# Two small weight products at other places in TensorE's order, one product fewer in the fine stage, and another throwaway tile

**Trace summary.** One profiled execution on the slowest core, in us unless ns is written; L12 is line 12 of the kernel. 1 busy time (PEld: TensorE's weight loads), 2 busy tenths in 40 slices (PEclk: granted clock), 3 DMA queues, 4 the chain that ended last, 5 costly groups with the idle time before them and its releaser, 6 DMA issues.

```text
span 42.6 us, 749 instructions; the slowest of 8 cores (40.6 to 42.6 us)
## 1 busy us (share of the span) xinstructions
PE 35.2 (83%) x233; PEld 23.6 (55%) x233; DVE 21.0 (49%) x93; ACT 20.0 (47%) x60; POOL 8.4 (20%) x30
## 2 busy tenths in 40 slices
PE   0699959999899959997799987799698996899510
PEld 0232339881599837762777542772385755888100
DVE  1999387508996768466725033508311034900340
ACT  0985098910799600077153740042988218970000
POOL 4685701220599700002400000000000000000000
PEclk9999999999999999999999999999999999999999
DMA  0096306996859989989960000000000000000012
GB/s 0 20 192 33 133 0 156 387 314 175 171 149 333 356 262 361 385 277 338 346 246 23 0 0 0 0 0 0 0 0 0 0 0 0 8 15 0 0 53 70
DMA packets 1908, 5.11 MB, mean 120 GB/s; under 512 B 352, under 2 KB 1008, under 8 KB 1648
## 3 DMA queue, kind: packets, MB, share of 16 engines
q1 hardware_dynamic: 1760, 4.93, 39.7%
q10 hardware_dynamic: 144, 0.13, 0.9%
HBM read 4.93 MB, written 0.13 MB: 119 GB/s over the span
## 4 chain that ended last, share of the span: by engine, by line
PE 58%; DVE 15%; DMA 10%; ACT 6%; issue 5%; SPq 1%; DVEq 0%
DMA ct<-in_coupling_t 10%; PE psum L374 9%; PE psum L343 5%; PE psum L261 4%; PE psum L835 3%; PE psum L277 3%; PE psum L289 3%; PE psum L809 2%; PE psum L787 2%; PE psum L327 2%; PE psum L813 2%; PE psum L320 2%; PE psum L302 2%; PE psum L351 2%; PE psum L307 2%
## 5 line engine op out<-in xcount | busy, mean ns | idle before, releaser
L261 PE MATMUL psum<-stir 128*128 128x512 f16 x24 | 9.9, 499 | 1.5 <-DVE stir L648 1.5
L261 PEld LDWEIGHTS psum<-stir 128*128 128x128 f16 x24 | 3.0, 127 | 3.6 <-issue 1.6
L374 PE MATMUL psum<-w_dn,hid 128*128 128x256 f32 x16 | 3.7, 384 | 0.4 <-DVE hid L488 0.4
L374 PEld LDWEIGHTS psum<-w_dn,hid 128*128 128x128 f32 x16 | 3.0, 190 | 1.0 <-issue 0.6
L787 PE MATMUL psum<-wkt,wqt 128*128 128x256 f32 x8 | 2.3, 393 | 0.0
L343 PE MATMUL psum<-w_gu,head 128*32 128x256 f32 x32 | 1.9, 381 | 0.2 <-DVE head L478 0.2
L387 ACT ACTIVATE log_var<-mv,ln_eps 128x1 f32<-128x1 f32 x1 | 0.3, 295 | 3.8 <-DVE mv L432 3.8
L787 PE MATMUL psum<-wo_sb,wvt 128*128 128x256 f32 x8 | 2.1, 379 | 0.0
L491 DVE TENSOR_TENSOR y<-psum,x 128x256 f32<-128x256 f32 x1 | 0.4, 424 | 2.9 <-PE psum L374 2.9
L575 ACT ACT_TABLE_LOAD x1 | 1.3, 1283 | 1.2 <-PEq L1036 1.2
L426 ACT ACTIVATE sg<-psum 128x256 f32<-128x256 f32 x4 | 1.3, 381 | 1.1 <-PE psum L351 1.1
(11 more groups left out here) (211 smaller groups left out, 84.9 us busy)
## 6 DMA issues: line engine op xcount, KB each, us to landing
w_gu<-in_w_gate_up_t SPq DMA_DIRECT2D x1, 2048.0 KB, 11.3
w_dn<-in_w_down_t SPq DMA_DIRECT2D x1, 1024.0 KB, 14.2
ct<-in_coupling_t SPq DMA_DIRECT2D x1, 256.0 KB, 4.1
wqt<-in_wq_t SPq DMA_DIRECT2D x1, 256.0 KB, 3.0
wkt<-in_wk_t SPq DMA_DIRECT2D x1, 256.0 KB, 3.5
wvt<-in_wv_t SPq DMA_DIRECT2D x1, 256.0 KB, 3.8
wo_sb<-in_wo SPq DMA_DIRECT2D x1, 256.0 KB, 5.9
xf<-in_x_feat ACTq DMA_DIRECT2D x1, 128.0 KB, 2.5
```

The costliest lines, as they stand in the source:

```text
L261: mm(psum[:, to, :], stir[:, 0:P], stir[:, :], start=True, stop=True)
L374: last = mm(psum[:, Y_BANK, 0:N], hid[:, at, :], w_dn[:, at, :], start=(n == 0 and j == 0), stop=(n == len(GATED_OF) - 1 and j == HALF // ...
```

**Old kernel.**

| | us |
|---|---|
| time, median of 3 runs | 44.54 (44.10 to 44.86) |
| profiled execution, own time | 44.3 |
| its span, core 7, the slowest | 42.6 |
| spans of cores 0 to 7 | 40.8, 41.3, 40.6, 41.2, 41.1, 42.6, 40.8, 42.6 |
| TensorE matmul busy | 35.2 (83%), 233 instructions |
| VectorE busy | 21.0 (49%) |
| ScalarE busy | 20.0 (47%) |
| GpSimd busy | 8.4 (20%) |

**Reference program.**

```python
# a recurrence over the 128 tokens (256 oscillators, RK4 steps), coupled by tanh(q) @ coupling.T
r  = fhn(cond, cond, x, coupling, bias)
# causal attention, width 256
xn = layernorm(r) * gamma + beta
q, k, v = xn @ qkv[:, :256], xn @ qkv[:, 256:512], xn @ qkv[:, 512:]
x  = x + softmax(causal(q @ k.T / 16)) @ v @ o_proj + r
# second attention over the 256 features, head width 8; head 1 stands for all 16
q, k, v = x.T @ Wq[1], x.T @ Wk[1], x.T @ Wv[1]
s  = (q @ k.T) / sqrt(8) * cond + (1 - cond) * -1e30
h  = tile(softmax(s) * cond[:, None] @ v, 16) @ Wo          # (256, 128), then transposed
# gated feed-forward
x  = x + (silu(h.T @ Wg.T) * (h.T @ Wu.T)) @ Wd.T
```

**Change tried.**

- `a2`'s product goes from behind the product with `wvo` to behind the transposes of `xn`, in bank 7, and ScalarE copies it out before `ex` and not after `vo`.
- `spread`'s product goes from the same place to behind the scores of the second attention (bank 1), and ScalarE copies it out after `ext2`. The wait for `v2_done` goes ahead of it.
- In the fine stage VectorE adds `curb` and `less` of the second half into `comb`, and TensorE has one product for both; the first half keeps two. The product `coupled(0, 1)` goes behind the first half's last one.
- `stir` is 128 columns wide and no longer 512; the throwaway products read it four times over. Their numbers change: in the recurrence 7 to 8 at the start and 1 to 2 after the first box sums; in the tail those behind the transposes of `xn` go (1 to 0), and 3 become 2 behind the second scores.

```diff
--- before.py
+++ after.py
@@ -71,8 +71,8 @@
 P_FROM_1 = -P_SHIFT * (1.0 - EPS_P * STEP / 2 * BETA) * SHARE / P_TIMES
 CORNER = math.sqrt(DT / (12.0 * UNIT_C * COARSE))
 
-WARM = [7, 1, 3, 1]
-WARM_TAIL = [0, 1, 1, 1, 1, 1, 1, 3, 1, 1]
+WARM = [8, 1, 3, 2]
+WARM_TAIL = [0, 0, 1, 1, 1, 1, 1, 2, 1, 1]
 GUESS_DECAY = 0.25
 STAGES = 4
 
@@ -129,7 +129,7 @@
         ones = sb("ones", [P, 1])
         mid_ones, mid_less, mid_t = [sb(n, [P, M + 1]) for n in ("mid_ones", "mid_less", "mid_t")]
         keep_p = sb("keep_p", [P, NC, M + 2])
-        stir = sb("stir", [P, BANK], F16)
+        stir = sb("stir", [P, P], F16)
         next_p = sb("next_p", [P, T])
         first = sb("first", [P, T])
         fine_bias, coarse_bias, corner_bias = [sb(n, [P, 1]) for n in ("fine_bias", "coarse_bias", "corner_bias")]
@@ -175,6 +175,7 @@
         eadd = sb("eadd", [P, NC, M + 2])
         dq_turn = sb("dq_turn", [P, NC, M + 2], F16)
         turn_mid = sb("turn_mid", [P, NC, T], F16)
+        comb = sb("comb", [P, T])
         trace = sb("trace", [P, NC, T])
 
 
@@ -218,12 +219,12 @@
 
         names = ("ct_in cond_in xf_in qk_in vo_in xt_in hm_in w2_in gu_in dn_in out_done "
                  "zeroed consts diags id_done rows_done late_rows t_done np_done kept_done m3_done sel_done "
-                 "cond_done decay_done guess_done starts_done rate_done still_done d_16_done stir_done ramp_done late_diags turn_diag_done c_16_done c_16_act "
+                 "cond_done decay_done guess_done starts_done rate_done still_done d_16_done stir_done ramp_done late_diags turn_diag_done comb_done c_16_done c_16_act "
                  "cmid_done csq_done cth_done cp_done ccub_done cgrow_done cps_done cadd_done cq_done "
                  "fgrow_done fps_done fadd_done q_done q_sum_done th_done sq_done both_sq_done curb_done less_done "
                  "open_sq_done fall_done corner_done q_tok_psum q_tok_done grow_done res_psum radd_done dq_done "
                  "th_sq_done sech_done d_th_done d_p_done turn_psum eadd_done dq_turn_done turn_mid_done swing_done "
-                 "ok_sums ok_done ok_psum flag_done folded folded_out head_zeroed").split()
+                 "ok_sums ok_done ok_psum flag_done folded folded_out a2_psum a2_done carried_psum carried_done head_zeroed").split()
         s = {n: sem(n) for n in names}
 
         tail_names = ("tq_ready tq_copied stats_done mv_done log_done rstd_done xn_done xnt_psum xnt_dve xnt_act "
@@ -258,15 +259,17 @@
         def keep_warm(to, times):
 
             for _ in range(times):
-                mm(psum[:, to, :], stir[:, 0:P], stir[:, :], start=True, stop=True)
+                mm(psum[:, to, :], stir[:, :], stir[:, None, :].to_broadcast([P, BANK // P, P]), start=True, stop=True)
 
         def tail_pe(pe, s, warm=WARM_TAIL, again=False, last_fold=None):
-            keep_warm(2, warm[0])
             pe.wait_ge(s["xn_done"], 1)
             for c in range(NC):
                 last = nc.tensor.transpose(psum[:, 1 + 5 * c, 0:P], xn[:, c * P:(c + 1) * P], ident[:, :])
             last.then_inc(s["xnt_psum"], 1)
-            keep_warm(2, warm[1])
+            if not again:
+                pe.wait_ge(w2_in, 16 * 3)
+                pe.wait_ge(folded_out, 1)
+                mm(psum[:, 7, 0:P], wq2[:, :], wk2[:, :], start=True, stop=True).then_inc(a2_psum, 1)
 
             pe.wait_ge(s["xnt_dve"], 1)
             pe.wait_ge(s["xnt_act"], 1)
@@ -278,7 +281,7 @@
                 last.then_inc(s["z_psum"], 1)
             if last_fold is not None:
                 last_fold()
-            keep_warm(7, warm[2])
+            keep_warm(6, warm[2])
             pe.wait_ge(s["z_dve"], 1)
             pe.wait_ge(s["z_act"], 1)
             for k in range(NC):
@@ -288,21 +291,16 @@
             for k in range(NC):
                 last = mm(psum[:, 4, 0:N], xnt[:, k, :], wvo[:, k, :], start=(k == 0), stop=(k == NC - 1))
             last.then_inc(s["vo_psum"], 1)
-            if not again:
-                pe.wait_ge(w2_in, 16 * 3)
-                mm(psum[:, 0, 0:P], wq2[:, :], wk2[:, :], start=True, stop=True).then_inc(folded, 1)
-                pe.wait_ge(sel_done, 2)
-                mm(psum[:, 0, P:2 * P], sel[:, :], wo2_sb[:, :], start=True, stop=True).then_inc(folded, 1)
-            keep_warm(7, warm[3])
+            keep_warm(6, warm[3])
             pe.wait_ge(s["ex_done"], 1)
             nc.tensor.transpose(psum[:, 6, 0:T], ex[:, :], ident[:, :]).then_inc(s["ext_psum"], 1)
-            keep_warm(7, warm[4])
+            keep_warm(1, warm[4])
             pe.wait_ge(s["ext_done"], 1)
             pe.wait_ge(s["vo_done"], 1)
+            pe.wait_ge(a2_done, 1)
             mm(psum[:, 7, 0:N], ext[:, :], vo[:, :], start=True, stop=True).then_inc(s["o_psum"], 1)
             keep_warm(5, warm[5])
 
-            pe.wait_ge(folded_out, 4)
             pe.wait_ge(s["x1_done"], 1)
             mm(psum[:, 0, 0:N], a2[:, :], x1[:, :], start=True, stop=True).then_inc(s["z2_psum"], 1)
             for c in range(NC):
@@ -313,6 +311,10 @@
             pe.wait_ge(s["x1h_done"], 1)
             for c in range(NC):
                 mm(psum[:, 2 + c, 0:N], z2[:, c * P:(c + 1) * P], x1h[:, :], start=True, stop=True).then_inc(s["s2_psum"], 1)
+            pe.wait_ge(s["v2_done"], 1)
+            if not again:
+                pe.wait_ge(sel_done, 2)
+                mm(psum[:, 1, P:2 * P], sel[:, :], wo2_sb[:, :], start=True, stop=True).then_inc(carried_psum, 1)
             keep_warm(7, warm[7])
             for c in range(NC):
                 pe.wait_ge(s["ex2_done"], c + 1)
@@ -320,7 +322,6 @@
                     last = nc.tensor.transpose(psum[:, 4 + c, k * P:(k + 1) * P], ex2[:, c, k * P:(k + 1) * P], ident[:, :])
                 last.then_inc(s["ext2_psum"], 1)
                 keep_warm(7, warm[8])
-            pe.wait_ge(s["v2_done"], 1)
             for c in range(NC):
                 pe.wait_ge(s["ext2_done"], c + 1)
                 for k in range(NC):
@@ -359,6 +360,7 @@
                 weigh_at_once()
             else:
                 weigh(0)
+                pe.wait_ge(carried_done, 1)
                 weigh(1)
             pe.wait_ge(s["weighed_act"], 1)
             if again:
@@ -375,9 +377,9 @@
                               stop=(n == len(GATED_OF) - 1 and j == HALF // P - 1))
             last.then_inc(s["y_psum"], 1)
 
-        def fold_out(act, folds, to, of, scale=1.0):
+        def fold_out(act, folds, to, of):
             act.wait_ge(folded, folds)
-            nc.scalar.activation(to, of, ACT.Copy, scale=scale).then_inc(folded_out, 1)
+            nc.scalar.activation(to, of, ACT.Copy).then_inc(folded_out, 1)
 
         def tail_act(act, s, again=False):
 
@@ -398,13 +400,12 @@
             nc.scalar.activation(z[:, 1, :], psum[:, 3, 0:T], ACT.Copy).then_inc(s["z_act"], 1)
             if not again:
                 fold_out(act, 4, wvo[:, :, :].rearrange("p c n -> p (c n)"), psum[:, 0, :])
+                act.wait_ge(a2_psum, 1)
+                nc.scalar.activation(a2[:, :], psum[:, 7, 0:P], ACT.Copy, scale=DK ** -0.5).then_inc(a2_done, 1)
             act.wait_ge(s["nmax_done"], 1)
             nc.scalar.activation(ex[:, :], sm[:, :], ACT.Exp, bias=nmax[:, :], accum_out=rsum[:, :]).then_inc(s["ex_done"], 1)
             act.wait_ge(s["vo_psum"], 1)
             nc.scalar.activation(vo[:, :], psum[:, 4, 0:N], ACT.Copy).then_inc(s["vo_done"], 1)
-            if not again:
-                fold_out(act, 6, a2[:, :], psum[:, 0, 0:P], DK ** -0.5)
-                fold_out(act, 6, spread[:, :], psum[:, 0, P:2 * P])
             act.wait_ge(s["z2_psum"], 1)
             nc.scalar.activation(z2[:, :], psum[:, 0, 0:N], ACT.Copy).then_inc(s["z2_done"], 1)
             act.wait_ge(s["v2_psum"], 1)
@@ -417,6 +418,9 @@
             for c in range(NC):
                 act.wait_ge(s["ext2_psum"], c + 1)
                 nc.scalar.activation(ext2[:, c, :], psum[:, 4 + c, 0:N], ACT.Copy).then_inc(s["ext2_done"], 1)
+            if not again:
+                act.wait_ge(carried_psum, 1)
+                nc.scalar.activation(spread[:, :], psum[:, 1, P:2 * P], ACT.Copy).then_inc(carried_done, 1)
             nc.scalar.preload_act_table_set("silu_and_others")
             act.wait_ge(s["weighed_psum"], 1)
             nc.scalar.activation(weighed[:, 0, :], psum[:, WEIGHED_BANK[0], 0:HALF], ACT.Copy).then_inc(s["weighed_act"], 1)
@@ -500,6 +504,7 @@
 
         out_done, gu_in, dn_in, w2_in, head_zeroed = s["out_done"], s["gu_in"], s["dn_in"], s["w2_in"], s["head_zeroed"]
         folded, folded_out, sel_done = s["folded"], s["folded_out"], s["sel_done"]
+        a2_psum, a2_done, carried_psum, carried_done = s["a2_psum"], s["a2_done"], s["carried_psum"], s["carried_done"]
         main = ctx.enter_context(ExitStack())
         block = main.enter_context(nc.Block())
 
@@ -737,6 +742,10 @@
                 dve.wait_ge(s["q_sum_done"], c + 1)
```

(30 more changed lines are left out.)

**After the run.** The edit saved 4.1% of the run time.

The changed kernel takes 43.04 us in the median of four timed executions (42.36 to 45.18), the kernel before on the same chip 44.51 us (44.10 to 44.86). The ratio is 0.959 with a 95% interval of 0.950 to 0.968: 1.84 us less, 1.45 to 2.23. The four executions of the changed kernel took 45.18, 42.36, 43.62 and 42.46 us, and two more took 42.77 and 42.58 us.

The account below looks back on a forecast made before the run. TensorE was taken to bound both places where the order changes; 44.54 us less 0.75 (weight products), 0.2 (fine stage) and 0.5 (clock) gave 43.1 us, range 42.3 to 44.0; faster by over 2% 0.78, within 2% 0.2, slower 0.02.

Parts of the forecast that it names:

- The two weight products: Between the first attention's product with vo and the transpose of ex: moved into pauses, free there, 0.75 us gained.
- The fine stage: Second half: one of two 0.22 to 0.24 us products goes; dq's first scan ahead of radd caps the gain at 0.2 us.
- The clock: At the start: earlier-filled stir and two added throwaway products probably raise a slow core's clock earlier; 0 to 1.4, counted 0.5 us.
- The way to the other side: Start: coarse products 0.4 us late, slowest core's clock still late; z delayed 0.2 us, other gains 0.6 us; 44.6 us, no gain.

**Why the prediction held, and where its terms were off.**

Main cause. The time fell from 44.51 to 43.04 us (43.1 us was forecast), ratio 0.959 (0.950 to 0.968), for two reasons of about the same size. The moved weight products free 0.76 us on every core, and fuller throwaway work at the start lets TensorE's clock rise before the stretch that waits for it, on the cores where it used to rise after it. From the coarse products to the start of the fine stage such a core took 3.72 us (from 5.96 us) and another core of the same execution 2.47 us (from 5.89 us), so a late clock costs 1.25 us; the latest start of the fine stage fell from 9.72 to 8.66 us. A third part, one product less, gives 0.12 us.

The nearness of 43.04 to 43.1 us is in part luck. Two of the four timed executions of the changed kernel were held up (45.18 us by a late transfer, 43.62 us by something that no trace shows), and the median lies between them and two at 42.36 and 42.46 us. Without the two the gain is 1.84 us, where 1.45 us was forecast: the clock was counted too low and the fine stage too high.

The two weight products. It was forecast that they leave the way between the product with `wvo` and the transpose of `ex`, cost nothing at their new places, and give 0.75 us. The stretch from the statistics to the feed-forward's last product fell from 18.70 to 17.94 us. With these two moved alone, it fell by as much (17.93 us), and the transpose stood 1.26 and not 2.01 us behind the start of the product before it. The step held to 0.01 us because the rows priced it: 0.41 and 0.42 us of instructions on the chain of waits, less some 0.08 us, as TensorE now waits for `ex` (ScalarE is done with it at 22.59 us, the throwaway product ends at about 22.66 us, the transpose starts at 22.74 us). At the new places they delay nothing: from the transposes of `xn` to the product for `z` it is 1.03 us on core 5, before and after. The pauses that took them in were read from the timeline: TensorE waited for the copies of `xn`'s transposes and, later, for the second softmax.

The fine stage. It was forecast that one product of about 0.22 us goes and 0.2 us arrive, capped by VectorE, whose first scan of `dq` stands in front of the second half's `radd`. Only 0.12 us arrived: 7.91 to 7.79 us, the same with this part alone. Two things were missed, both small. The product `coupled(0, 1)` went behind the first half, and with it the work that had covered the wait for the second half of `th`: TensorE's stretch shrank from 2.78 to 2.64 us, and with the product put back at its place to 2.56 us, the full 0.22 us. That wait accounts for the shortfall in the changed kernel, where the second `radd` starts 0.27 us behind the point at which TensorE is through with the stage, as it did before. With the product put back, `radd` came sooner but the total did not move, since the scans of `dq`, 0.43 us each before, took 0.49 and 0.52 us (0.57 and 0.43 us in the changed kernel). So in the changed kernel the first scan was not the cap, though it ends only 0.05 us ahead of `radd` (with the product put back it ends just where `radd` starts, so both bind there); what took the rest back was the second scan, priced at its old duration.

The clock. It was forecast that two added throwaway products and the earlier filled tile give the late cores their clock sooner, between 0 and 1.4 us, 0.5 us in the sum. The mechanism held, the size was too small: 1.84 us less 0.76 and 0.12 us leaves about 1.0 us for it. With this part alone, none of 80 core spans was over 42.0 us, where 17 of 152 of the kernel before were 42.1 us or more and set the time in 11 of 19 executions (medians 43.41 and 44.12 us). With this part alone undone, three of four executions had a core 1.3 us or more above the median span; in the one of them that was traced, that core had three throwaway products at 1.26 us, the 1.2 GHz level, where the others take 0.81 us. The 0.5 us was a choice inside a wide range with no row behind it. What counts is the slowest of eight cores, and a lateness that hits one core in nine hits most executions. How much it gives depends on how many executions of before have a late core: 0.7 us between the two medians just named, and about 1.0 us here, where the times before, 44.10 to 44.86 us, are all those of executions with a late core (44.05 to 44.67 us in the 19; those without took 43.15 to 43.48 us).

Why the late cores were late. Before, TensorE stood idle ahead of the coarse products on the two late cores, 0.47 and 0.51 us by the profile's count, until the coupling matrix had landed. Cores whose matrix came earlier went on without a pause, and on three of them the clock rose between 6.5 and 7.2 us; but some cores with the same pause had their clock in time, so the pause alone decides nothing. The Trainium skill, "TensorE: Matmul & The Clock Gate", section "Part 1: The HAM clock gate", says that the default is the throttled state, that activity releases it, and that the moment of the transition varies because it depends on where in a free-running window the first product falls. The traces agree as to the variation: with one program and the first product at 1.46 us on every core, the clock was up at 4.8 us on one core and not at 9.4 us on another. The same page puts the spread, under sustained products, at half a microsecond either way, and the loss at under 1% of a typical span; here, with pauses of up to 0.7 us between the products, the spread is over 4 us and the late rise costs 1.25 of 41 us, 3%, and the measurement decides. That the narrower tile alone doesn't bring the clock is shown by the run with the narrow tile and the old numbers: two of eight cores had their coarse products at 1.2 GHz and started the fine stage at 10.07 us. With the added products as well, none of 24 traced cores was still at 1.2 GHz ahead of the fine stage, so they are needed; on the chip of that run this rests on one execution. Whether the added products would do it with the wide tile, 0.4 us later, was not tried.

The way to the other side was that the added products run at 1.2 GHz into the coarse products, which then start 0.4 us late, while the clock still rises late on the slowest core. The first half of it came: on a core whose clock rose only at about 6.4 us, the coarse products started at 5.73 us, directly behind the throwaway ones, and not at 5.33 us as on a core that was at 2.4 GHz sooner. But that core's coupling matrix had come early, so the fine stage started at 8.19 us, within the range of the others, and the slowest core lost nothing. The second half didn't come on any of the 24 traced cores. Of 48 spans of the changed kernel one, 41.7 us, is as long as a late core would be, and no trace tells why. A late clock is one candidate; a late transfer of `hm` is another, as in two other kernels it made a traced core wait 0.6 and 0.8 us longer ahead of the statistics.

**What to carry to other kernels.**

Small products that nothing near waits for belong into pauses that the timeline shows, and not between a long product and the step that waits for it: this move came out within 0.01 us of its price from the chain and the timeline. When an instruction moves, ask what wait it covered at its old place, and when an engine's slack is used up, what its next instructions take beside the other engines. Where the slowest of several cores sets the time, look at all of them ahead of predicting: a clock that rises late on one core in nine cost 11 of 19 executions about 1.0 us, and a ratio that leaves such executions out shows none of it. A long span alone doesn't say which cause it has: a late clock and a late transfer look alike until the stretches are read.

**What the runs showed of the hardware that was not expected.**

The granted clock of the profile's rows reads 1.00 from the start of the span, even where 512 columns take 0.43 us each (core 5 before: 1.00 in every stretch up to 10 us, with three throwaway products at 1.32 us from 9.37 us). At the start the level has to be read from the durations: three throwaway products in 1.32 us or in 0.81 us.

A late transfer can cost a second time through the clock. In the execution profiled after the change, core 3 had `hm`, the conditioning row, only at 17.38 us, 8.2 us behind its issue (5.6 us on core 0), and VectorE waited for it ahead of the statistics. TensorE ran out of weight products at 18.10 us and stood idle for 1.32 us, until `xn` was there (0.20 us on core 0). The table by stretches of that core; the columns are us, their length, the busy us and instructions of PE, PEld, DVE, ACT and POOL, and then the granted clock, the DMA share and GB/s:

```profile
16.00:18.00 2.00, 1.95 (x10) 1.53 (x10) 0.43 (x1) 0.00 (x0) 0.00 (x0) 1.00 0.89 238
18.00:20.00 2.00, 0.68 (x4) 0.41 (x4) 1.30 (x6) 1.47 (x5) 0.07 (x1) 1.00 0.89 250
20.00:22.00 2.00, 1.82 (x10) 1.66 (x10) 1.19 (x4) 0.35 (x1) 0.65 (x1) 0.64 0.98 373
22.00:24.00 2.00, 2.00 (x8) 1.54 (x8) 0.00 (x0) 0.98 (x3) 0.00 (x0) 0.51 0.93 393
24.00:26.00 2.00, 1.85 (x10) 1.00 (x9) 0.65 (x3) 0.82 (x4) 0.00 (x0) 1.00 0.38 160
```

TensorE is busy for 0.68 of 2 us from 18 us on, and then the granted clock falls to 0.51, the 1.2 GHz level, until about 24 us. The eight products of `z` took 1.95 us and not 1.13 us, and the statistics to the last product 19.54 us and not 17.94 us. So 1.6 of the 2.8 us by which this core's span is above core 0's came of this stretch, 1.1 us of the wait for the transfer, and 0.1 us of its later start. It doesn't follow every such wait: with `coupled(0, 1)` put back at its old place, VectorE waited on core 4 until 16.90 us for `hm`, 0.8 us more than usual, and the statistics to the last product took 17.93 us all the same.

VectorE's scans of `dq` vary from 0.43 to 0.57 us at one shape, with GpSimd's work on `open_at` and `swing` around them, and the sum of two squares takes 0.49 us beside GpSimd's subtraction and 0.29 us half a microsecond later (core 0 after, 10.61 and 11.34 us). The Trainium skill, "SBUF — State Buffer", section "Who interferes with whom", says that a VectorE instruction with two inputs in SBUF contends with a GpSimd instruction that reads SBUF. The slow sum agrees with it, but the fast one ran beside GpSimd too (`sech`, 11.34 to 11.73 us), and so did `q_sum` at 9.54 us (0.29 us, beside the subtraction from 9.58 us), so being beside it doesn't suffice here. For the scans it is not settled either, as one of before ran beside `swing` (core 0: 11.93 to 12.36 us, `swing` from 12.15 us) at 0.43 us, and no run moved GpSimd's work away.
